# Gram blocks through a DRAM scratch, read back with features as rows

## The edit

ScalarE copies the Gram matrices of four steps into one tile with the sample innermost. Four pairs of DMAs per four steps write it to a scratch in DRAM. 17 reads per part bring it back with one feature per partition (a diagonal of the Gram matrix per 32 partitions) in pieces of 32 samples, 128 bytes. A block is read in three parts of 256, 128 and 128 samples, and split into high and low halves and multiplied per 128 samples. Both sets of TensorE turns and the copies behind them are gone. The slots of all back work are new; the last part of the last block is written and read by three queues. The order of the features in the weights follows the new layout.

```diff
+READS = ((0, 2), (2, 3), (3, 4))
...
-    for _i, _m in ((6, (0, 1, 2)), (7, (3, 4, 5, 6)), (8, (7, 8, 9))):
-        SLOTS[_at + _i] += [("turn_gram", _b, _q) for _q in _m]
-    for _i, _m in ((9, (0, 1)), (10, (2, 3)), (11, (4,))):
-        SLOTS[_at + _i] += [("turn_feat", _b, _c) for _c in _m]
-    for _i, _items in parts("linear", 4, 15, range(11, 20)):
...
+REAR = {"linear": ((-3, 1), (0, 4), (8, 11), (10, 13)), "x": (2, 3, 5, 7), "turn_z": (14, 15, 15), "again": 13, "layer1": ((16, 18), (18, 20), (20, 22), (22, 25)), "layer2": ((24, 27), (27, 29)), "sum_x": 23, "layer3": 29}
+BEGIN = {"linear": ((4, 5), (5, 7), (10, 11), (11, 14)), "x": (5, 7, 8, 9), "turn_z": (15, 15, 17), "again": 17, "layer1": ((18, 20), (20, 22), (21, 23), (23, 25))}
...
-            def move_gram(k):
...
-                for j in range(4):
-                    r = slice(PJ * j, PJ * j + PJ)
-                    sp.dma_start(gram_all[r, at, :], gram_now[r, k % GB, j, :, :]).then_inc(s_gm[k % GB], 16)
-                sp.dma_start(extra_all[:, at, :], extra_now[:, k % GB, :, :]).then_inc(s_gm[k % GB], 16)
+        def write_pairs(engine, n, j):
+
+            r, i = slice(PJ * j, PJ * j + PJ), n % 2
+            at = pairs[4 * n + j]
+            engine.dma_start(at[0:PJ * PJ * TI].rearrange("(p f) -> p f", p=PJ),
+                             gram_now[r, i, j].rearrange("p q t -> p (q t)")).then_inc(s_gw[i], 16)
+            engine.dma_start(at[PJ * PJ * TI:].rearrange("(e q t) -> q e t", e=2, q=PJ),
+                             extra_now[r, i, 2 * j:2 * j + 2, :]).then_inc(s_gw[i], 16)
+
+        def read_pairs(engine, b, part, d, done):
+
+            first, last = READS[part]
+            at = pairs[4 * (4 * b + first):4 * (4 * b + last)]
+            cols = slice(first * P, last * P)
+            if d <= ND:
+                row = (PJ + 1) * TI
+                src = at[:, d * TI:d * TI + PJ * row].rearrange("a (p s) -> p a s", s=row)[:, :, 0:TI]
+                to = feat[PJ * ((d - 1) % 4):PJ * ((d - 1) % 4) + PJ, (d - 1) // 4, cols]
+            else:
+                src = at[:, PJ * PJ * TI + ND * TI:].rearrange("a (p t) -> p a t", t=TI)
+                to = feat[0:ND + PJ, FCH - 1, cols]
+            engine.dma_start(to.rearrange("p (a t) -> p a t", t=TI), src).then_inc(done, 16)
...
+            def read(b, part):
+                first, last = READS[part]
+                for n in range(4 * b + first, 4 * b + last):
+                    sp.wait_ge(s_gw[n % 2], 128 * (n // 2 + 1))
+                if b == 0:
+                    sp.wait_ge(dw, 3)
+                else:
+                    sp.wait_ge(d_fl, 4 * (b - 1) + last)
...
+                if n % 4 == 3:
+                    write(k // 4)
+                if n == 7 and s > 0:
+                    read(s, 0)
+                if n == 11:
+                    if s == 0:
+                        read(s, 0)
+                    read(s, 1)
+                if n == 15:
+                    read(s, 2)
...
-                    gram_now[:, k % GB, :, 4 * g:4 * g + 4, :].rearrange("p j (b t) q -> p b t j q", b=2),
+                    gram_now[:, n % 2, :, :, at].rearrange("p j q (b t) -> p b t j q", b=2),
...
-            def turn_feat(b, c):
-                act.wait_ge(s_ft, FCH * b + c + 1)
-                nc.scalar.activation(f_hi[:, c, :], ps_b[c % 2][:, :], ACT.Copy).then_inc(a_fh, 1)
+            def split_feat(b, j):
...
+                r = slice(j * P, (j + 1) * P)
+                nc.scalar.activation(f_hi[:, :, r], feat[:, :, r], ACT.Copy).then_inc(a_fh, 1)
```

More of the change, by code:

```diff
@@ L55 @@
 BS = GROUP // 4
-QC = PJ + 2
+QC = PJ + 1
 TW = 4 * PJ + 8
 TS = 8
+TI = 4 * TS
 ALL = SUPERS * STEPS
[L60 to L63, removed]
+ND = PJ // 2
+ROFF, SXOFF, ONEOFF = PJ * ND + PJ - ND, PJ * ND + 64, PJ * ND + 96
 FCH = 5
 FEAT = FCH * P
+READS = ((0, 2), (2, 3), (3, 4))
 WINDOW = 6
@@ L90, in u_pieces, with parts @@
     return out
[L93 to L111, removed]
+def parts(name, unit, first, last):
+    n = PRODUCTS[name]
+    cuts = [n * i // (last - first) for i in range(last - first + 1)]
+    return [(first + i, (name, unit, *cuts[i:i + 2])) for i in range(last - first) if cuts[i] < cuts[i + 1]]
 PRODUCTS = {"linear": 15, "layer1": 15, "layer2": 12}
@@ L119, in put, with put_x @@
         SLOTS[2 * STEPS * s + at] += [(name, s, *args) for name, *args in items]
[L122 to L130, removed]
+def put_x(s, *at):
+    for name, i in zip(("dense_split", "dense_product", "x_sums", "x_spread"), at):
+        SLOTS[i].append((name, s))
+REAR = {"linear": ((-3, 1), (0, 4), (8, 11), (10, 13)), "x": (2, 3, 5, 7), "turn_z": (14, 15, 15), "again": 13, "layer1": ((16, 18), (18, 20), (20, 22), (22, 25)), "layer2": ((24, 27), (27, 29)), "sum_x": 23, "layer3": 29}
+BEGIN = {"linear": ((4, 5), (5, 7), (10, 11), (11, 14)), "x": (5, 7, 8, 9), "turn_z": (15, 15, 17), "again": 17, "layer1": ((18, 20), (20, 22), (21, 23), (23, 25))}
+put_x(0, 0, 1, 2, 3)
+put_x(1, 27, 28, 29, 30)
 SLOTS[2 * STEPS].append(("sum_x", 0))
@@ L133 @@
     _at = 2 * STEPS * (_b + 1)
-    for _i, _m in ((6, (0, 1, 2)), (7, (3, 4, 5, 6)), (8, (7, 8, 9))):
-        SLOTS[_at + _i] += [("turn_gram", _b, _q) for _q in _m]
-    for _i, _m in ((9, (0, 1)), (10, (2, 3)), (11, (4,))):
-        SLOTS[_at + _i] += [("turn_feat", _b, _c) for _c in _m]
-    for _i, _items in parts("linear", 4, 15, range(11, 20)):
-        SLOTS[_at + _i] += [(_name, _b, *_cut) for _name, *_cut in _items]
-    if _b + 2 < SUPERS:
[L141 to L145, removed]
+    _plan = {**REAR, **BEGIN} if _b == 0 else REAR
+    for _name in PRODUCTS:
+        for _unit, _cut in enumerate(_plan[_name]):
+            if _name == "linear":
+                SLOTS[_at + _cut[0] - 1].append(("split", _b, _unit))
+            for _i, (_what, *_args) in parts(_name, _unit, *_cut):
+                SLOTS[_at + _i].append((_what, _b, *_args))
+    if _b + 2 < SUPERS:
+        put_x(_b + 2, *(_at + _i for _i in _plan["x"]))
+    for _c, _i in enumerate(_plan["turn_z"]):
+        SLOTS[_at + _i].append(("turn_z", _b, _c))
+    SLOTS[_at + _plan["again"]].append(("dense_again", _b))
     if _b + 1 < SUPERS:
-        SLOTS[_at + 32].append(("sum_x", _b + 1))
-    SLOTS[_at + 36].append(("layer3", _b))
+        SLOTS[_at + _plan["sum_x"]].append(("sum_x", _b + 1))
+    SLOTS[_at + _plan["layer3"]].append(("layer3", _b))
 LOADS = [("x", 0), ("x", 1), ("x", 2), ("again", 0), ("x", 3), ("again", 1), ("again", 2), ("again", 3)]
@@ L264, in build @@
         shift_t = prod[:].rearrange("p w d -> p (w d)").rearrange("p (k e) -> p k e", k=4)
-        w_raw = feat[:].rearrange("p j f -> p (j f)").rearrange("p (c m) -> p c m", c=5)
+        w_raw = feat[:]
         zn_flat = zn[:].rearrange("p j k -> p (j k)")
-        yrow = [xb[0:1, :] if b == SUPERS - 2 else feat[0:1, 0, 0:512] for b in range(SUPERS)]
-        xa = [zn_flat[:, 1024:1536] if s < 2 else feat[:, 0, 0:512] for s in range(SUPERS)]
+        yrow = zn_flat[0:1, 1024:1536]
+        xa = xb[:]
         w2_raw = zn_flat[:, 0:4 * H2].rearrange("p (c m) -> p c m", c=4)
@@ L275, in build @@
         h2 = zn_flat[:, 0:2 * 512].rearrange("p (m b) -> p m b", m=2)
-        h1f = [feat[:, m, 0:512] for m in range(4)]
+        h1f = [zn_flat[:, 512 * m:512 * m + 512] for m in range(2)]
         d_hi_flat, d_lo_flat = (d[:].rearrange("p c b -> p (c b)") for d in (d_hi, d_lo))
@@ L297, in build @@
         a_xr, a_dh, a_xs, a_xd = sem("rstd_x_copied"), sem("dense_high"), sem("x_squared"), sem("std_x_ready")
-        a_f, a_fh, a_sdo, a_zh, a_eh = (sem("gram_in_feat"), sem("feat_high"), sem("std_o_ready"),
-                                        sem("z_high"), sem("dense_high_again"))
+        a_fh, a_sdo, a_zh, a_eh = (sem("feat_high"), sem("std_o_ready"), sem("z_high"),
+                                   sem("dense_high_again"))
         a_h1, a_h2, a_yo = sem("h1_ready"), sem("h2_ready"), sem("y_row_ready")
-        s_gm = [sem(f"gram_moved_{b}") for b in range(GB)]
+        s_gw = [sem(f"pairs_written_{i}") for i in range(2)]
+        s_pr = [sem(f"pairs_read_{i}") for i in range(len(READS))]
+        s_pl = sem("last_pairs_read")
         d_prod, d_var, d_rs, d_sc, d_lo_u = (sem("t_times_s"), sem("var_s_ready"), sem("rstd_s_ready"),
@@ L342, in store, with write @@
                 sp.wait_ge(a_yo, b + 1)
-                sp.dma_start(out[b:b + 1, :], yrow[b]).then_inc(s_out, 16)
-            def move_gram(k):
[L346 to L350, removed]
-                for j in range(4):
-                    r = slice(PJ * j, PJ * j + PJ)
-                    sp.dma_start(gram_all[r, at, :], gram_now[r, k % GB, j, :, :]).then_inc(s_gm[k % GB], 16)
-                sp.dma_start(extra_all[:, at, :], extra_now[:, k % GB, :, :]).then_inc(s_gm[k % GB], 16)
+                sp.dma_start(out[b:b + 1, :], yrow).then_inc(s_out, 16)
+            def write(n):
+                sp.wait_ge(a_z, 8 * n + 8)
```

(118 more changed lines are left out.)

78 lines of the change are left out of this document (42 added, 36 removed).

## What the kernel has to compute

```python
x = layer_norm(dense_t @ Wd.T, gd, bd)
y = layer_norm(jnp.einsum('bnd,ed->bne', sparse_t, Ws), gs, bs)
y = layer_norm(jnp.einsum('bne,pn->bep', y, Wsi), gsi, bsi)
y = jnp.swapaxes(y, 1, 2)
T = jnp.concatenate([x[:, None, :], y], axis=1)          # 33 x 128 per sample
Z = jnp.einsum('bnd,bmd->bnm', T, T)                     # the Gram matrix
out = layer_norm(Z[:, TRIL_I, TRIL_J] @ Wl.T, gl, bl) * mask
...
h = jnp.concatenate([z, r_dense_t], axis=1)
h = jnp.maximum(h @ W_top1 + b_top1, 0.0)
h = jnp.maximum(h @ W_top2 + b_top2, 0.0)
y = h @ W_top3
```

## The kernel as it stood

| | |
|---|---|
| median of three runs | 657.06 us |
| the profiled execution | 657.92 us |
| its span | 656.1 us |
| TensorE matmuls busy | 573.9 us (87%) |
| VectorE busy | 505.5 us (77%) |
| ScalarE busy | 438.6 us (67%) |
| GpSimd busy | 403.3 us (61%) |
| moves of the Gram rows, 32 KB each | 256 and 64 |
| DMA packets | 37699 |

### Profiler output for the unedited kernel

How to read it: one execution, slowest core, us unless ns; L and a number is a source line. 1 busy time by engine, 2 the same in 40 slices (tenths; PEclk the granted TensorE clock), 3 DMA queues, 4 the chain that set the end, 5 groups by cost and what they waited for, 6 DMA issues and landing times.

```text
span 656.1 us, 10373 instructions
## 1 busy us (share of the span) xinstructions
PE 573.9 (87%) x3465; PEld 490.0 (75%) x3465; DVE 505.5 (77%) x978; ACT 438.6 (67%) x1013; POOL 403.3 (61%) x421
## 2 busy tenths in 40 slices
PE   3878777887799999899999988999899988996968
PEld 3656666876688878789788877888888877875755
DVE  3799999588979899877778999777798998741321
ACT  0467877497787668677886677777886686754023
POOL 6777777777777777777777777777777730000000
PEclk9999989798999999999999999999999999997979
DMA  7122112211112222112123221211121220001000
GB/s 225 26 49 68 46 45 72 92 47 46 47 34 59 80 49 75 36 47 48 37 54 81 47 73 46 47 46 47 27 63 46 47 72 13 22 22 41 1 0 0
DMA packets 37699, 33.23 MB, mean 51 GB/s; under 512 B 20593, under 2 KB 29553, under 8 KB 37391
## 3 DMA queue, kind: packets, MB, share of 16 engines
q1 hardware_dynamic: 24335, 18.92, 9.8%
q0 software_dynamic: 13312, 13.66, 9.5%
HBM read 22.03 MB, written 0.01 MB: 34 GB/s over the span
## 4 chain that ended last, share of the span: by engine, by line
PE 56%; DVE 13%; POOL 13%; issue 8%; ACT 8%; DMA 1%; SPq 0%; DVEq 0%; ACTq 0%
PE ps_b L564 19%; POOL emb L393 13%; PE ps_z L489 11%; PE ps_u L468 6%; PE ps_t L453 4%; PE ps_y L479 4%; PE ps_y L480 3%; DVE var_y L939 3%; PE ps_b L547 3%; DVE tvec L948 2%; PE ps_t L445 2%; ACT ysq L681 1%; DVE upair L912 1%; ACT ushift L675 1%; DVE z_lo L1017 1%
## 5 line engine op out<-in xcount | busy, mean ns | idle before, releaser
L393 POOL DMA_INDIRECT emb<-in_table,ids x416 | 402.1, 967 | 126.7 <-issue 125.9
L489 PE MATMUL ps_z<-tvec 128*128 128x136 f32 x1024 | 144.1, 285 | 4.1 <-issue 2.1
L489 PEld LDWEIGHTS ps_z<-tvec 128*128 128x128 f32 x1024 | 135.3, 193 | 11.7 <-issue 4.7
L693 ACT ACTIVATE gram_now<-ps_z 128x512 f32<-128x512 f32 x128 | 76.5, 598 | 42.9 <-PE ps_z L489 39.5
L939 DVE TENSOR_REDUCE var_y<-ysq 128x16 f32<-128x512 f32 x128 | 85.1, 681 | 20.8 <-ACT ysq L681 18.7
L681 ACT ACTIVATE ysq<-ps_y 128x512 f32<-128x512 f32 x128 | 74.0, 592 | 38.0 <-PE ps_y L480 37.9
L912 DVE TENSOR_TENSOR upair<-ps_u,upair 64x512 fp32r<-64x512 f32 x128 | 88.3, 689 | 12.5 <-ACT ushift L675 8.5
L479 PE MATMUL ps_y<-upair,wg_hi 128*128 128x512 f32 x128 | 61.4, 480 | 29.0 <-issue 25.8
L948 DVE TENSOR_TENSOR tvec<-ps_y,rstd_y 128x512 f32<-128x512 f32 x128 | 82.4, 686 | 2.2
L468 PE MATMUL ps_u<-mix,scaled 128*128 128x192 f32 (+4 forms) x512 | 83.9, 308 | 0.1
L674 ACT ACTIVATE upair<-ps_u 64x512 fp32r<-64x512 f32 x128 | 75.6, 591 | 11.4 <-PE ps_u L468 6.9
(11 more groups left out here) (160 smaller groups left out, 884.5 us busy)
## 6 DMA issues: line engine op xcount, KB each, us to landing
gram_all<-gram_now SPq DMA_DIRECT2D x256, 32.0 KB
emb<-in_table,ids POOLq DMA_INDIRECT x416, 2.4
dense<-in_dense SPq DMA_DIRECT2D x8, 512.0 KB, 3.9
extra_all<-extra_now SPq DMA_DIRECT2D x64, 32.0 KB
feat<-in_Wl SPq DMA_DIRECT2D x1, 1280.0 KB, 9.2
feat<-in_W SPq DMA_DIRECT2D x1, 1280.0 KB
zn<-in_W SPq DMA_DIRECT2D x1, 512.0 KB, 10.1
ids<-in_ids SPq DMA_DIRECT2D x1, 208.0 KB, 2.2
```

Source lines behind the costliest of these rows:

```text
L393: nc.gpsimd.indirect_dma_start(emb[it % 2][:, i, g, :], None, a["table"], bass.IndirectOffsetOnAxis(ap=ids[:, it, g, i:i + 1], axis=0),).t ...
L489: mm = pe.matmul(ps_z[:, t // 2, (t % 2) * TW:(t % 2 + 1) * TW], tv[:, 0:4 * PJ], tv, start=True, stop=True)
L693: nc.scalar.activation(gram_now[:, k % GB, :, 4 * g:4 * g + 4, :].rearrange("p j (b t) q -> p b t j q", b=2), src[:, :, :, 0:4 * PJ].rearr ...
```

## Measured

Faster: a run takes 3.8% less time than it did.

The kernel after takes 631.93 us (median of four runs, 629.13 to 632.8) against 657.21 us for the kernel before on the same chip. The ratio is 0.9615, with a 95% interval of 0.9587 to 0.9643: about 25 us less.

What follows compares the result with a forecast made beforehand. The prediction took TensorE as the fullest engine around the change, with the last block's tail wholly on the chain. It summed 657 - 25 (steps) - 15 (tail) - 2 (second dense split) = 615 us, between 598 and 642.

Steps and rivals of the forecast that it cites:

- the tail: Back work of the last block, wholly on the chain: 15 us less, and 2 us less from the second dense split.
- The gain inside the steps: Three blocks that turn among the steps: 8.5 us less each, 25 us in all.
- 15 us less up to the end of the linear products: Last block, from the last move's landing to the end of the linear products: 28.6 us shrinks to some 13.5 us.
- 2 us less behind it: Behind the last linear products: the second dense split, 1.24 us with ScalarE's half before it, leaves the chain.
- three of four tiles: Last block: three linear tiles done inside the steps or right behind them, leaving one tile of 3.7 us.
- some 13.5 us: Tail after the change: read issues 3.5 us, landing about 2, GpSimd's share and split 4, one tile 3.7; no lower clock.
- The landing of the reads with their split: Tail, before the last tile: a landing of about 2 us, then GpSimd's own share and the split, 4 us together.
- The turns in the steps: TensorE's 60 turns per block at 0.22 us each, worth 13 us, two thirds of it reaching the end.
- ScalarE's twelve copies per block: Copies in the steps that ScalarE loses; said to help the same steps, with no size of its own.
- the rival: Reads of 128-byte pieces cost four times 0.59 us; ScalarE stalls some 19 us per block, near 680 us; slower 0.12.
- the 8.5 us per block: Two thirds of the 13 us of turns, taken to reach the end in each of three blocks among the steps.

## Looking back

### Why the prediction was right in its direction and too high in its gain

The forecast was 615 us; the kernel took 631.93 us. The direction held, and the tail came out nearly as summed (16.3 us against 17). The gain inside the steps was taken as 25 us and was 8.7: the forecast took the turns for TensorE work whose time mostly reaches the end, which it did not, and left out that ScalarE's own copies get slower.

**The main cause of the 25 us.** The stage that turned the Gram blocks is gone as a whole. With nearly all of its turns and ScalarE's copies left out, the kernel before took 640.6 us, 18.6 us less (ratio 0.9717, 0.967 to 0.9763). It is not TensorE's turning time alone that counted in it: with 45 of the 60 turns per block left out and every copy kept, it was only 7 us less (650.66 us, ratio 0.9893, 0.983 to 0.9957). The rest came when 11 of ScalarE's 12 copies per block and the waits between the two engines went as well. Which of these two counts for more was not separated: in the full block ScalarE was busy 2.7 us less without the copies (102.43 against 105.14 us), and the block was 2.3 us shorter. The rest of the tail's gain, from 60.9 us without the turn stage to 51.2 us, comes for the most part with the linear tiles that no longer stand behind the steps: their last products took 9.86 us for 30 instead of 15.91 us for 60. Against these stands the slower copy, 8.6 us. Behind the first 16 steps, which vary with a wait for a gather, the profiled executions differ by 25.0 us; 17.8 us are the turn stage, the copy took 7.7 us back, so some 15 us, 12.3 of them in the tail, are left for the rest of the change. That estimate takes the effects to add up, which no run tested.

**The tail: right in its sum, partly by luck.** The tail is the back work of the last block, which has no steps beside it; its linear products come in four tiles of 15. The forecast had 15 us less up to the end of the linear products and 2 us less behind it. Between the last copy and the end of the linear products it went from 33.6 to 19.7 us, 13.9 us less, and behind it from 33.9 (656.1 - 622.2) to 31.5 us (631.0 - 599.5), 2.4 less. The write took 4.0 us from the end of the last copies to the first read, and the old moves had taken 4.3 us from there to the first turn; six reads took 2.8 us to issue, where 3.5 us were forecast. One step in it was wrong: three of four tiles were to be done by then, but two were. The third waited, since ScalarE's program has its split behind the waits for the write; TensorE idled 9.9 us and then ran 13 products at half the clock. Forecast were 3.7 us of products, measured 9.86 us for 30 of them. Behind the write the forecast had summed some 13.5 us (its terms add up to 13.2); it was 14.6 us (584.9 to 599.5). The products took 6.2 us more than forecast. The landing of the reads with their split, forecast as 6 us, put only 2.0 us between the last issue and the first product, because they ran beside the products of the third tile. That these two errors nearly cancelled is luck.

**The turns in the steps: the step that failed.** The forecast priced a turn at 0.22 us, hence 60 turns at 13 us a block, and let two thirds reach the end. Both factors were wrong. The price was read from the first 28 turns of the tail, where the granted clock was 0.52 (0.75 over the whole turning). These are windows of the kernel before, then a row of its timeline inside the steps:

```profile
593.60:599.75 6.15, 6.13 (x29) 5.92 (x30) 0.00 (x0) 2.11 (x6) 0.00 (x0) 0.52 0.28 85
593.60:607.40 13.80, 11.49 (x61) 10.16 (x62) 2.58 (x4) 6.20 (x16) 0.00 (x0) 0.75 0.12 38
```

```profile
466.81 2.29 PE L547 MATMUL ps_b<-ident,gram_all 128*128 128x128 f32 x16
```

In the steps, at a granted clock of 1.00, 16 turns take 2.29 us, 0.14 us each, so a block's 60 are 8.6 us. And of those little reached the end: leaving out 45 turns, 6.4 us by that price, shortened a full block by 1.4 us; leaving out the stage with nearly all its copies shortened it by 3.7 us. TensorE being 93 to 99% busy in a window did not mean that its work set the length of the step. With the 45 turns left out it was busy 4.5 us less in the full block and idle for 10.5 us instead of 7.5, and where the turns stand its wait for a copy of ScalarE grew from 0.82 to 1.55 us.

**The copy: missing from the sum.** The forecast counted ScalarE's twelve copies per block as saved and did not price the new form of the two copies that every step makes. A copy that writes one number every 128 bytes took 1087 ns instead of 598 ns. With the copies written in rows again, and all else kept, the kernel after took 623.84 us: the strided write costs the change about 8.6 us. By the profiled executions 5 to 7 us lie in the steps and 2.6 us in the tail; 1.4 of the latter come from a clock that rose earlier in the run without the strided write, which may be chance. The Trainium skill has a rule for such writes, in "SBUF — State Buffer", section "Door 1: The DMA port swizzle (why `[64,N]` ≈ `[32,N]`)": SBUF has lines of 16 bytes, consecutive accesses to one line run at full bandwidth, and each access that crosses to a new line pays a penalty. The trace agrees in kind; the size, 0.49 us for 512 numbers, is this case's own.

**The tiles moved into the steps: not counted, at little cost.** The tiles taken out of the tail go into the last steps of the last block, where TensorE had room (busy for 12.7 of the 15.1 us behind the last scaling). With these 30 products put behind the last step, the steps that had held them got only 0.8 us shorter (106.7 against 107.5 us). For the tiles of the other blocks, which stand in fuller steps, this was not tried.

**The small reads: the rival did not come.** The way to a slower kernel was that a read of 128-byte pieces would cost four times a move. The reads took 0.43 us each to issue, less than the old moves' 0.59 us, and the splits waited for them for 1.8 us in all. The Trainium skill, "DMA: Bandwidth & Descriptors", section "Why small descriptors are slow (HBM only)", gives such pieces a fixed overhead each. The packets under 512 bytes went from 20593 to 51826. No run here measures that overhead by itself; the 1.8 us are all that the splits waited for reads.

**What stays open.** A full block of 16 steps gained 8.0 us. That is close to the 8.5 us per block of the forecast, but by luck, since the turn stage accounts for only 3.7 of it. ScalarE's new order accounts for 0.4 us (new order put into the kernel before) to 1.9 us (old order put back into the kernel after, 134.4 us), each by one profiled execution. The strided copy took 0.7 back. Some 3 us remain. Two parts of the change are left to explain them, and neither was tried by itself: the new slots, which spread the products over more of the steps, and the five turns of features per block with their copies, which the run without the turn stage had kept. TensorE's busy time in the block fell by 9.0 us in the kernel after (132.96 to 123.98), so there the block followed it, which it did not when 45 turns were left out.

The first block with back work got 2.5 us longer, although the turn stage is worth 7.2 us there. 2.0 us of that go with the strided copy. A likely reason for the rest, which no run tested, is that this stage now holds 40 linear products more, two tiles and a part of the third of the next block, which the new slots begin earlier, and TensorE spent 10.5 us more on the line of the products (48.21 against 37.67 us).

### What to carry to other kernels

Price an instruction in the stretch where it runs: the same turn took 0.22 us in the tail and 0.14 us in the steps, with a granted clock of 0.52 there and 1.00 here. Before crediting removed work of a full engine, ask what stands next to it in the order of the other engines: this stage, which alternates between two engines, was worth 18.6 us when nearly all of it was left out and 7 us when three of four turns were, with the copies kept. When a layout is changed for the benefit of a DMA, look at the engine that now writes it: one write with a stride took back a quarter of what the change would have brought here (8.6 us of 33.9 us, which is 1 - 0.9484 of 657.2 us, the gain with the copies in rows).

### What the runs showed of the hardware that was not expected

ScalarE's copy of 512 numbers per partition from PSUM to SBUF takes 598 ns with runs of 128 bytes and 1087 ns with single numbers 128 bytes apart; the small copy of 32 numbers takes 194 and 270 ns.

Taking work away from TensorE ahead of a long run of products can cost it the clock: with the turns of the tail thinned out, the stretch had a granted clock of 0.50 instead of 0.75, and the 60 products behind it took 16.62 us against 14.81 us. The opposite holds too: with 30 products put into the idle time ahead of the last 30, these took 7.15 us instead of 9.86 us.

TensorE waits 2.6 and 2.8 us for a gather in one of the first 16 steps in two of the four profiled executions with the old moves, and not in the other two. Those first steps took 138.2 and 139.4 us with the wait, 133.2 and 134.0 us without, a difference larger than several of the effects measured here.
